# A DLRM tower: Gram matrices on 64-column stationary tiles, three single-table rounds first, part of the first table on another DMA queue, and held-back gathers

### Which function is being tuned?

```python
e = jnp.stack([tbl_0[ids[:, 0]], ..., tbl_25[ids[:, 25]]], axis=1)        # (512, 26, 128)
all_vecs = jnp.concatenate([dense_proj[:, None, :], e], axis=1)            # (512, 27, 128)
interactions = jnp.einsum('bnd,bmd->bnm', all_vecs, all_vecs)
rows, cols = np.triu_indices(27, k=1)
z = jnp.concatenate([dense_proj, interactions[:, rows, cols]], axis=1)
h = jnp.concatenate([z, r_dense_proj], axis=1)                             # (512, 607)
h = jnp.maximum(h @ W_top1 + b_top1, 0.0)
h = jnp.maximum(h @ W_top2 + b_top2, 0.0)
y = h @ W_top3
```

### What was edited?

The Gram product of two neighbouring samples is computed in one matmul: a stationary tile of 64 columns (2 samples of 32 slots) against 54 moving columns (2 x 27), which gives four 27-column blocks of which two are used. A unit takes half as many matmuls and twice the PSUM columns; ScalarE copies it out in four pieces of 32 partitions, VectorE in two predicated copies. Tables 2, 3 and 6 form three single rounds in place of one single and one pair, so there are eight rounds. Half of table 2 (the first one-hot table) is loaded from ScalarE's queue. A round's ids come in one DMA. Eight of the first ten gathers wait for a count of one-hot matrices. The dense vectors and some batches move in the list of steps, and the copy of a batch walks its elements in another order.

```diff
--- before.py
+++ after.py
@@ -21,7 +21,9 @@
 QUAD = P // S
 GROUPS = P // S
 
+
 UNIT = 8
+PAIR = 2
 UNITS = GROUPS // UNIT
 GBANKS = 2
 HID1, HID2 = 512, 256
@@ -29,8 +31,8 @@
 
 
 HP = 125
-ROUNDS = [[2], [3, 6], [7, 8], [19, 21], [23, 25], [0, 4], [5, 12]]
-NK = [8, 8, 8, 8, 8, 10, 10]
+ROUNDS = [[2], [3], [6], [7, 8], [19, 21], [23, 25], [0, 4], [5, 12]]
+NK = [8, 8, 8, 8, 8, 8, 10, 10]
 NR = len(ROUNDS)
 WIDE = 2
 ONEHOT = [f for fs in ROUNDS for f in fs]
@@ -50,6 +52,9 @@
 HOTS = PIECE * PSLOTS
 GSLOTS = 6
 
+AFTER_HOT = {(0, 0, 2): 3, (0, 0, 3): 5, (0, 1, 0): 8, (0, 1, 1): 11, (0, 1, 2): 13, (0, 2, 0): 16, (0, 2, 1): 19,
+             (0, 2, 2): 22}
+
 FBANKS = 4
 
 
@@ -77,11 +82,11 @@
     def hot(r):
         return [("hot", r)]
 
-    out = hot(0) + [("dense",)] + hot(1) + batch(0, 0) + batch(0, 1) + hot(2) + batch(0, 2) + batch(0, 3)
-    out += hot(3) + batch(1, 0) + batch(1, 1) + hot(4) + batch(1, 2) + hot(5) + batch(1, 3) + batch(2, 0)
-    out += hot(6) + batch(2, 1) + batch(2, 2) + gram(0, 0, 1, 2, 3)
-    out += gram(1, 0) + batch(2, 3) + [("turn", 0)] + gram(1, 1) + [("l1", 0)] + gram(1, 2) + [("h1t", 0)]
-    out += gram(1, 3) + [("l2", 0)] + gram(2, 0) + [("turn", 1)] + batch(3, 0) + gram(2, 1)
+    out = hot(0) + hot(1) + batch(0, 0) + hot(2) + [("dense",)] + batch(0, 1) + hot(3) + batch(0, 2) + batch(0, 3)
+    out += hot(4) + batch(1, 0) + hot(5) + batch(1, 1) + batch(1, 2) + hot(6) + batch(1, 3) + batch(2, 0)
+    out += hot(7) + batch(2, 1) + gram(0, 0, 1, 2, 3)
+    out += gram(1, 0) + batch(2, 2) + [("turn", 0)] + gram(1, 1) + [("l1", 0)] + gram(1, 2) + [("h1t", 0)]
+    out += batch(2, 3) + gram(1, 3) + [("l2", 0)] + gram(2, 0) + [("turn", 1)] + batch(3, 0) + gram(2, 1)
     out += [("l1", 1)] + gram(2, 2) + [("h1t", 1)] + batch(3, 1) + gram(2, 3) + [("l2", 1)] + batch(3, 2)
     out += [("turn", 2)] + batch(3, 3) + gram(3, 0) + [("l1", 2)] + gram(3, 1) + [("h1t", 2)] + gram(3, 2)
     out += [("l2", 2)] + gram(3, 3) + [("turn", 3), ("l1", 3), ("h1t", 3), ("l2", 3)]
@@ -119,8 +124,8 @@
 
 
 
-BC_LANDS = [16 * sum(len(ROUNDS[m]) for m in range(r % TSLOTS, r + 1, TSLOTS)) for r in range(NR)]
-TABLE_LANDS = [2 * n for n in BC_LANDS]
+BC_LANDS = [16 * (r // TSLOTS + 1) for r in range(NR)]
+TABLE_LANDS = [32 * sum(len(ROUNDS[m]) for m in range(r % TSLOTS, r + 1, TSLOTS)) for r in range(NR)]
 
 
 def build(nc, ins, out):
@@ -162,7 +167,7 @@
         b2_hi = sb("b2_hi", [1, HID2], F32R)
         b2_lo = sb("b2_lo", [1, HID2], F32R)
         w3_bc = sb("w3_bc", [P, HID2], F32)
-        second = sb("second", [P, PAIR_COLS], I32)
+        second = sb("second", [P, PAIR, HALF], I32)
 
         pairs = sb("pairs", [P, 2, PAIR_COLS, GROUPS], F32)
         by_sample = sb("by_sample", [P, 2, QUAD, PAIR_COLS], F32)
@@ -237,8 +242,8 @@
                             src.rearrange("p (t s g) -> p t g s", t=TILES, s=S))
             n = len(BATCHES[step[2]])
             first = FIRST_GATHERED + sum(len(b) for b in BATCHES[:step[2]])
-            return copy(vec[:, step[1], :, first:first + n].rearrange("p (g s) n -> p n g s", s=S),
-                        src[:, 0:n * P].rearrange("p (n s g) -> p n g s", n=n, s=S))
+            return copy(vec[:, step[1], :, first:first + n].rearrange("p (g s) n -> p g s n", s=S),
+                        src[:, 0:n * P].rearrange("p (n s g) -> p g s n", n=n, s=S))
 
         def wait_copied(eng, i):
 
@@ -255,9 +260,10 @@
             else:
                 eng.wait_ge(piece_used, c + 1 - r)
 
-        def gram_block(i, columns):
-
-            return gram_ps[:, i % GBANKS, 0:UNIT * VECS].rearrange("p (g a) -> p a g", g=UNIT)[:, columns, :]
+        def gram_block(i, b, columns):
+
+            return gram_ps[:, i % GBANKS, 0:UNIT * PAIR * VECS] \
+                .rearrange("p (g b a) -> p b a g", g=UNIT, b=PAIR)[:, b, columns, :]
 
         def pair_block(t, u, columns):
 
@@ -272,28 +278,25 @@
                 slot = r % TSLOTS
                 if r >= TSLOTS:
                     sp.wait_ge(hot_made, PIECE * (piece(r - TSLOTS, 0) + NK[r - TSLOTS] // PIECE))
-                for k, f in enumerate(ROUNDS[r]):
-                    sp.dma_start(ids_bc[:, slot, k, :], ins["ids_t"][f:f + 1, :].to_broadcast([P, TILES * P])) \
-                        .then_inc(bc_landed[slot], 16)
+                n = len(ROUNDS[r])
+                own_ids = ins["ids_hot"][FIRST_OF[r]:FIRST_OF[r] + n, :].rearrange("(o n) q -> o (n q)", o=1)
+                sp.dma_start(ids_bc[:, slot, 0:n, :].rearrange("p n q -> p (n q)"),
+                             own_ids.to_broadcast([P, n * TILES * P])).then_inc(bc_landed[slot], 16)
                 if r >= TSLOTS:
                     sp.wait_ge(tab_lo_made, PIECE * (piece(r - TSLOTS, 0) + NK[r - TSLOTS] // PIECE))
                 for k, f in enumerate(ROUNDS[r]):
                     src = tables[f].rearrange("(p k) d -> p (k d)", p=HP)
-                    halves = [(0, NK[r] * D, table_landed[slot])]
-                    if r == 0:
-                        m = NK[0] // 2 * D
-                        halves = [(0, m, first_half_landed), (m, 2 * m, table_landed[slot])]
-                    for m, n, landed in halves:
-                        for a, b in ((0, 112), (112, HP)):
-                            sp.dma_start(tab_raw[a:b, slot, k, m:n], src[a:b, m:n]).then_inc(landed, 16)
+                    first = NK[0] // 2 * D if r == 0 else 0
+                    for a, b in ((0, 112), (112, HP)):
+                        sp.dma_start(tab_raw[a:b, slot, k, first:NK[r] * D], src[a:b, first:]) \
+                            .then_inc(table_landed[slot], 16)
 
             sp.dma_start(ids_sb[:], ins["ids"].rearrange("(q t) f -> q t f", t=TILES)).then_inc(ids_landed, 16)
-            load_tables(0)
-            load_tables(1)
-            sp.dma_start(dense[:], ins["r_dense_proj"].rearrange("(q t) d -> q t d", t=TILES)) \
-                .then_inc(dense_landed, 16)
-            for r in range(2, NR):
+            for r in range(NR):
                 load_tables(r)
+                if r == TSLOTS - 1:
+                    sp.dma_start(dense[:], ins["r_dense_proj"].rearrange("(q t) d -> q t d", t=TILES)) \
+                        .then_inc(dense_landed, 16)
                 if r == NR - 2:
                     for k in range(THIRDS):
                         sp.dma_start(w1_raw[:, k, :], ins["w1_pairs"][k]).then_inc(w1_landed[k], 16)
@@ -324,6 +327,8 @@
                     if n >= GSLOTS:
                         pool.wait_ge(fill_made, FILL_OF["batch", (n - GSLOTS) // NB, (n - GSLOTS) % NB] + 1)
                     for j, f in enumerate(BATCHES[i]):
+                        if (t, i, j) in AFTER_HOT:
+                            pool.wait_ge(hot_made, AFTER_HOT[t, i, j])
                         pool.indirect_dma_start(
                             out=gathered[:, n % GSLOTS, j, :], out_offset=None, in_=tables[f],
                             in_offset=bass.IndirectOffsetOnAxis(ap=ids_sb[:, t, f:f + 1], axis=0),
@@ -331,6 +336,12 @@
 
         @block.scalar
         def _(act):
+            half = NK[0] // 2 * D
+            for a, b in ((0, 112), (112, HP)):
+                act.dma_start(tab_raw[a:b, 0, 0, 0:half],
+                              tables[ONEHOT[0]].rearrange("(p k) d -> p (k d)", p=HP)[a:b, 0:half]) \
+                    .then_inc(first_half_landed, 16)
+
             def split_piece(c):
 
                 r, i = PIECES[c]
@@ -380,8 +391,10 @@
                         act.wait_ge(pairs_zeroed, 1)
                     if t >= 2 and u == 0:
                         act.wait_ge(by_sample_made, t - 1)
-                    nc.scalar.copy(pair_block(t, u, slice(0, PAIR_COLS)), gram_block(i, slice(HALF, VECS))) \
-                        .then_inc(first_taken, 1)
+                    for s in range(S):
+                        own = slice(QUAD * s, QUAD * (s + 1))
+                        nc.scalar.copy(pair_block(t, u, slice(0, PAIR_COLS))[own],
+                                       gram_block(i, s % PAIR, slice(HALF, VECS))[own]).then_inc(first_taken, 1)
                 elif kind == "turn":
                     t = step[1]
                     act.wait_ge(turned, t + 1)
@@ -455,12 +468,15 @@
                 elif kind == "gram":
                     _, t, u = step
                     i = UNITS * t + u
-                    dve.wait_ge(first_taken, i + 1)
-                    nc.vector.copy_predicated(pair_block(t, u, slice(0, HALF)),
-                                              second[:, 0:HALF].unsqueeze(2).to_broadcast([P, HALF, UNIT]),
-                                              gram_block(i, slice(0, HALF))).then_inc(second_taken, 1)
+                    dve.wait_ge(first_taken, S * (i + 1))
+                    for b in range(PAIR):
+                        if b > 0:
+                            dve.wait_ge(second_taken, PAIR * i + b)
+                        nc.vector.copy_predicated(pair_block(t, u, slice(0, HALF)),
```

(31 more changed lines are left out.)

### What does the profiler show before the change?

The page is one execution under the profiler, slowest core; times in us unless marked ns, Lnnn a source line. Parts: engine busy times, 40 slices in busy tenths (PEclk is TensorE's granted clock), DMA queues, the critical chain, the costliest instruction groups (busy, mean ns, idle before and its releaser), DMA issues.

```text
span 135.5 us, 3355 instructions
## 1 busy us (share of the span) xinstructions
PE 105.8 (78%) x1416; PEld 81.6 (60%) x1416; DVE 83.0 (61%) x173; ACT 51.5 (38%) x86; POOL 68.8 (51%) x60
## 2 busy tenths in 40 slices
PE   0079495843999999999999963379999995995880
PEld 0066273632888888888888652266777784683460
DVE  5386593267798999999999894036046066015101
ACT  3040706017739578594593430022222312130220
POOL 4787797775886888888888797800000000000000
PEclk9999999777799999999999998556999999999999
DMA  2999999999437999998101111200000000000000
GB/s 69 233 278 256 329 259 276 259 276 247 115 94 207 252 277 337 246 263 251 38 28 39 39 44 44 58 19 7 5 5 0 5 5 0 5 5 0 0 0 3
DMA packets 7677, 16.49 MB, mean 122 GB/s; under 512 B 2007, under 2 KB 2648, under 8 KB 7662
## 3 DMA queue, kind: packets, MB, share of 16 engines
q1 hardware_dynamic: 5998, 12.87, 35.9%
q0 software_dynamic: 1664, 3.41, 9.7%
HBM read 16.27 MB, written 0.00 MB: 120 GB/s over the span
## 4 chain that ended last, share of the span: by engine, by line
PE 42%; DVE 29%; issue 7%; DMA 6%; another core or an unknown queue 5%; ACT 5%; SPq 3%; DVEq 0%; ACTq 0%
DVE hot L422 14%; PE gram_ps L543 9%; DVE tab_lo L426 8%; DMA dense<-in_r_dense_proj 6%; PE fill_ps L595 6%; PE fill_ps L507 6%; PE fill_ps L509 5%; PE l_ps L566 3%; SPq L288 2%; ACT vec L233 2%; PE fill_ps L529 2%; PE l_ps L570 2%; PE l_ps L573 2%; PE l_ps L569 2%
## 5 line engine op out<-in xcount | busy, mean ns | idle before, releaser
L327 POOL DMA_INDIRECT gathered<-in_tbl,ids_sb x52 | 67.9, 1307 | 18.6 <-issue 14.6
L507 PE MATMUL fill_ps<-hot,tab_hi 125*128 125x512 f32 x112 | 47.1, 421 | 14.1 <-issue 9.5
L422 DVE TENSOR_SCALAR hot<-ids_bc,row_id 125x1024 fp32r<-125x1024 int32 (+1 forms) x60 | 43.0, 717 | 9.2 <-remote 4.4
L509 PE MATMUL fill_ps<-hot,tab_lo 125*128 125x512 f32 x112 | 46.0, 411 | 0.0
L507 PEld LDWEIGHTS fill_ps<-hot,tab_hi 125*128 125x128 f32 x112 | 22.5, 201 | 21.0 <-issue 11.6
L344 ACT CAST tab_hi<-tab_raw 125x512 fp32r<-125x512 f32 (+1 forms) x30 | 17.9, 602 | 28.6 <-PE fill_ps L509 9.1
L426 DVE TENSOR_TENSOR tab_lo<-tab_raw,tab_hi 125x256 fp32r<-125x256 f32 (+1 forms) x60 | 23.8, 397 | 3.8 <-issue 2.5
L509 PEld LDWEIGHTS fill_ps<-hot,tab_lo 125*128 125x128 f32 x112 | 22.5, 201 | 4.4
L543 PE MATMUL gram_ps<-vec 128*32 128x27 f32 x1024 | 15.1, 203 | 7.6 <-issue 5.9
L543 PEld LDWEIGHTS gram_ps<-vec 128*32 128x32 f32 x1024 | 12.5, 118 | 11.9 <-issue 9.9
L459 DVE COPY_PREDICATED pairs<-second,gram_ps 128x104 f32<-128x104 int32 x16 | 4.2, 269 | 22.5 <-ACT pairs L383 22.4
(11 more groups left out here) (46 smaller groups left out, 59.4 us busy)
## 6 DMA issues: line engine op xcount, KB each, us to landing
tab_raw<-in_tbl SPq DMA_DIRECT2D x8, 448.0 KB
ids_bc<-in_ids_t SPq DMA_DIRECT2D x13, 256.0 KB
tab_raw<-in_tbl SPq DMA_DIRECT2D x4, 560.0 KB
gathered<-in_tbl,ids_sb POOLq DMA_INDIRECT x52
w_raw<-in_w_pairs SPq DMA_DIRECT2D x3, 256.0 KB
w_sb<-in_W_top SPq DMA_DIRECT2D x1, 512.0 KB
tab_raw<-in_tbl SPq DMA_DIRECT2D x2, 224.0 KB
tab_raw<-in_tbl SPq DMA_DIRECT2D x8, 52.0 KB
```

Source lines behind the costliest of these rows:

```text
L327: pool.indirect_dma_start(out=gathered[:, n % GSLOTS, j, :], out_offset=None, in_=tables[f], in_offset=bass.IndirectOffsetOnAxis(ap=ids_sb ...
L422: nc.vector.tensor_scalar(hot[0:HP, (PIECE * c + k) % HOTS, 0:n, :], ids_bc[0:HP, slot, 0:n, :], row_id[0:HP, j:j + 1], None, ALU.is_equal ...
L507: nc.tensor.matmul(into, tab_hi[0:HP, c % PSLOTS, f, k * D:(k + 1) * D], one_hot, start=first, stop=False)
L509: used = nc.tensor.matmul(into, tab_lo[0:HP, c % PSLOTS, f, k * D:(k + 1) * D], one_hot, start=False, stop=last)
```

### How fast was the old version?

| | before |
|---|---|
| time, median of 3 | 138.68 us (138.11 to 139.51) |
| profiled execution | 137.31 us, its span 135.5 us |
| TensorE busy | 105.8 us (78%), 1416 matmuls |
| VectorE busy | 83.0 us (61%) |
| ScalarE busy | 51.5 us (38%) |
| GpSimd busy | 68.8 us (51%) |
| DMA | 16.49 MB, mean 122 GB/s over the span |
| one-hot and split on VectorE (L422, L426) | 43.0 and 23.8 us busy |
| Gram matmuls (L543) | 15.1 us busy, 1024 instructions |
| copies of a Gram unit: ScalarE (L383), VectorE (L459) | 252 and 269 ns each, 16 of each |

### What was expected?

The one-hot stage was taken as bound by data, then VectorE; in the Gram stage TensorE takes 0.76 us a unit when fed but starves from 83 to 89 us. Sum: 138.7 - 6 - 3 + 2 = 131.7 us, range 127 to 137.5 us.

### What happened to the run time?

The kernel now needs 5.7% more time.

The time rose from 139.12 us (137.42 to 142.44, 10 runs) to 147.75 us (145.2 to 150.44, 10 runs). The ratio is 1.0572 (95% interval 1.05 to 1.0644), so the kernel became about 8 us slower. The profiled execution took 147.41 us, its span 145.6 us against 135.5 us.

The account below looks back on a forecast made before the run.

Parts of the forecast that it names:

- The Gram terms: Gram stage: 3 us gained from less starvation of TensorE, 2 us lost to more ScalarE copies and a second predicated copy.
- the one-hot term: One-hot stage, bound by data then VectorE: ends at 69 us instead of 75 us, 6 us gained.
- The Gram unit: TensorE in the Gram stage: a fed unit stays near 0.76 us, 32 instructions of 54 columns streaming as much as 64 of 27.
- its strongest rival: Gram stage: two 64-column tiles overlap less, a unit takes 1.5 us, 16 units lose 12 us, about 143 us; slower 0.08.
- The last unit's way out: End of the Gram stage: four ScalarE copies and a second predicated copy add 1 us, perhaps 1 us in earlier tiles.
- the starved stretch of TensorE: Gram stage, 83 to 89 us, matmuls only in handfuls: half as many instructions need about half the starvation, 3 us gained.
- The held gathers: Gathers delayed during the one-hot stage: about 6 us late but with slack, leaving bandwidth to the tables.

### Why was the prediction wrong?

The forecast was 131.7 us, 7 us faster; the kernel became about 8 us slower. The main cause is the 64-column Gram unit: it takes 1.07 us on TensorE at full clock where the unit of 32-column tiles takes 0.68 us. With the 64-column Gram and its copies alone the kernel took 144.87 us, 4.2% (3.4 to 5.0%) over the kernel before, about 5.8 of the 8 us. With everything else of the change alone it took 140.87 us, 1.25% (0.2 to 2.3%) over, about 1.7 us.

So both halves of the sum failed. The Gram terms (3 us gained, 2 us lost) were to bring 1 us and cost 5.8 us, 6.8 us off; the one-hot term was to bring 6 us and, with all that came along, cost 1.7 us, 7.7 us off. Only the first explains why the kernel became so much slower; both together explain the distance to 131.7 us.

- **The Gram unit was forecast to stay at 0.76 us, as 32 instructions of 54 columns stream as much as 64 of 27.** This is the failed step that made the kernel slower. The time of these small matmuls is not streamed columns. With all tiles put on the same columns of the array, the 32-column unit went from 0.68 to 2.14 us and the 64-column unit from 1.07 to 2.00 us; with half the moving columns the 64-column unit stayed at 1.05 us. Four narrow tiles overlap 3.1 times, two wide ones only 1.9 times, and with 27 moving columns each a spread wide instruction costs 32.8 ns, a narrow one 10.6 ns. From the first turn to the end there are 11 units: 11 x 0.39 us = 4.3 us, most of the 5.1 us by which that stretch grew. This growth holds in every trace: the stretch took 42.4 to 44.6 us in the three kernels that have only 32-column units as before, and 48.8 to 49.6 us in the three with the 64-column units of the change, whatever the rounds and gathers were. The Trainium skill, TensorEngine Tiling (Array Packing), When to Use Tiling, gives 4x column tiling for 32 columns and 2x for 64; the runs agree in kind with 3.1 and 1.9 times. The prediction named this as its strongest rival, with 1.5 us for a unit and 143 us for the kernel, and gave slower only 8 chances in 100. The true unit was milder than the rival's, but the gains it was set against did not come.
- **The last unit's way out was forecast at 1 us more, with perhaps 1 us in the earlier tiles.** The first held: VectorE's transpose ended 2.73 us after TensorE's last Gram work in place of 1.63 us, 1.1 us. The second showed in the first tile: in the kernel after, TensorE waited 1.37 us for VectorE's copies before it could start the unit ahead of the first turn; the kernel before has no such wait there.
- **Half the instructions were forecast to halve the starved stretch of TensorE, 3 us gained.** It went the other way, from 6 us to 16 us. As long as GpSimd gathers, Gram instructions reach TensorE in handfuls that start 0.7 us or a multiple of it apart, 32 columns or 64. Without the 13 gathers of the last tile the changed kernel dropped from 147.75 to 134.48 us, its first two pairs of units ran in 2.08 us each, and its first turn came at 83.67 us in place of 96.81 us. With 32-column tiles and the new rounds the stretch still lasted 17 us. In all six traces with all gathers the first turn came 4.6 to 7.5 us after the last gather was issued (at 87.1 to 90.2 us), however early the one-hot stage had ended.
- **The one-hot stage was forecast to end at 69 us in place of 75 us, 6 us gained.** This term failed twice. What comes earlier waits in the starved stretch: in the trace of the kernel before, the one-hot work ended at 75.20 us and the first turn came at 91.84 us; in the trace of a kernel that differs from it only in Gram units behind the first turn, it ended at 71.34 us and the first turn came at 94.03 us. And the gain was read from one execution, in which the stage ended late. It ended at 69.7, 71.3, 72.6 and 75.2 us in the four traces with the old rounds and at 69.8, 71.8, 72.0 and 72.5 us in the four with the new ones: the means differ by 0.7 us, which is nothing beside the spread. Why the new rounds brought no more is in part open. In the trace with the earliest end (69.7 us, old rounds) TensorE's one-hot matmuls are 39% of the span on the chain that ended last, so there TensorE, and not VectorE as forecast, set the pace.
- **The held gathers were forecast to be late without harm, as they run far ahead of their use.** They did not have that slack. TensorE waited for gathers for 0.8 to 2.8 us in the four traces with held gathers, 2.6 us in the kernel after, and not at all in the four without; in the kernel after, the chain that ended last ran through GpSimd's gathers for 21% of the span, from 20 us up to a wait of TensorE that ended at 62.9 us. (Some batches also moved in the list of steps, which was not separated.) Their end also became the end of the starved stretch. In the three traces with held gathers and none left out the last one was issued at 89.3 to 90.2 us, in the three with none held at 87.1 to 87.9 us: about 2 us, which fits the 1.7 us that the rest of the change cost. A kernel that keeps the rounds and drops only the hold was not tried, so that cause stays argued.

### What carries over to other kernels?

Before widening a stationary tile to save instructions, look at how many tiles work side by side on the array; for the small matmuls here that counted for far more than the moving columns. When an engine idles with "issue" in a stretch, find what else runs exactly until it ends, since an earlier start then only lengthens the wait. Check a gain read from one trace of a DMA-fed stage against a second execution: here one kernel's stage ended 3.9 us apart in two. Before holding work back, look for the first wait on it, since being ahead at the start is not slack later.

### What did the runs show of the hardware?

- While GpSimd issued gathers (one each 1.25 us, DMA share only 0.2), dense streams of Gram matmuls were fed to TensorE mostly in handfuls of 1 to 7 at multiples of about 0.7 us. It began 1.3 us after the first Gram matmul in the shortest case, 4.9 us in the kernel after, and 10.9 us in the kernel with the 64-column Gram alone. Taking away the gathers took the handfuls away in both kernels. Whether GpSimd's issuing or the packets' traffic does it was not separated.
- A late block of instructions does not explain it. The starved 15.7 us of the kernel after hold no packet of the instruction queues, only those of the gathers:

```profile
DMA packets 348, 0.71 MB, mean 45 GB/s; under 512 B 176, under 2 KB 176, under 8 KB 348
...
q0 software_dynamic: 348, 0.71, 16.8%
```

- The Trainium skill, Runtime: NRT & Kernel Launch, Instruction fetch mechanics, says that the fetch of instructions in 16 KiB blocks is mostly hidden. The kernel after without its last gathers agrees: a packet of an instruction queue at 84.6 us falls into a unit that still ran in 1.07 us. The starved stretch holds no such packet, so that rule does not reach it; what holds the matmuls up there is open.
- In the starved stretch the granted clock fell from 2.4 to 1.2 GHz (0.50 in the window from 80 to 90 us) and stayed there until about 100 us, so the first units after it took 1.96 us in place of 1.14 us.
- At full clock a 32-column matmul instruction cost 10.6 ns with 27 moving columns and 14.1 ns with 54 when spread over four column groups, and 33.4 ns with 27 on one; a 64-column one 33 ns with either width when spread over two, and 62.5 ns with 54 on one.
- The order in which a copy walks its elements counted: copying three vectors of a batch (128x384) from PSUM took 544 ns on ScalarE and 557 ns on VectorE in the kernel after, where the vectors, which lie side by side in `vec`, are the innermost loop, and 921 and 801 ns in the kernel before, where they are the outermost.
